# Row sums shared by columns between VectorE and GpSimd, in place of row sums on TensorE and VectorE

### Which function is being tuned?

```python
# r_inputs: (1024, 12500) f32, embeddings: (12500, 64) f32
out = jnp.matmul(inputs, embeddings)
s = jnp.sum(inputs, axis=-1, keepdims=True)
out = jnp.where(s > 0, out / s, jnp.zeros_like(out))
```

### Which lines change?

The data are packed part by part into one flat array: the head, ten body tiles of eight chunks and two of four (in a ring of four slots), tail tiles of 2, 2, 2, 1 and 1 chunks in buffers of their own, and the last chunk as two column halves, `near` (with the embedding) and `far`. TensorE no longer sums rows of single chunks. Each chunk's 1,024 columns are four quarters of 256: VectorE adds the first 172 columns of each quarter to `run_sum` in PSUM, GpSimd the other 84 to `total` in SBUF. VectorE's last two additions write `total`, and TensorE then sums `total` over the partitions, once.

```diff
-CHUNK_TILE = 4
-BODY = 22
-WIDE = 17
-SIZES = [CHUNK_TILE] * BODY + [2] * 3 + [1] * 3
-SLOTS = 9
+SLOTS = 4
+BODY_SIZE = 8
+SIZES = [8] * 10 + [4] * 2
+BODY = len(SIZES)
+TAIL = [2, 2, 2, 1, 1]
...
+    SHARE = 172
...
+        run_sum = ps("run_sum", [P, BATCH])
...
+            for n in range(BODY):
                 if n >= SLOTS:
                     sp.wait_ge(multiplied, n - SLOTS + 1)
-                    wait_added(sp, n - SLOTS)
-                at, size = HEAD_ROWS + P * sum(SIZES[:n]), SIZES[n]
-                sp.dma_start(slot(n)[:, 0:size, :],
-                             packed[at:at + P * size, :].rearrange("(p c) w -> p c w", c=size)
+                    sp.wait_ge(dve_added, added_count(n - SLOTS))
+                    sp.wait_ge(pool_added, added_count(n - SLOTS))
+                sp.dma_start(ring[n % SLOTS][:, 0:SIZES[n], :].rearrange("p c w -> p (c w)"), source(body[n])
                              ).then_inc(landed[n % SLOTS], 16)
+            for i in range(len(TAIL)):
+                sp.dma_start(tail_x[i][:].rearrange("p c w -> p (c w)"), source(tail[i])
+                             ).then_inc(tail_landed[i], 16)
+            sp.dma_start(near_x[:], source(near)).then_inc(near_landed, 16)
+            sp.dma_start(far_x[:], source(far)).then_inc(far_landed, 16)
...
+            def multiply_quarters(x, q, last=False):
+                for h in range(2):
+                    mm = nc.tensor.matmul(acc[DIM * h:DIM * (h + 1), QUARTER * q:QUARTER * (q + 1)],
+                                          near_x[:, HALF:HALF + DIM], x[:, QUARTER * h:QUARTER * (h + 1)],
+                                          start=False, stop=last)
                 return mm
...
+            for n in range(BODY):
+                pe.wait_ge(landed[n % SLOTS], 16 * (n // SLOTS + 1))
+                for c in range(SIZES[n]):
+                    mm = multiply(ring[n % SLOTS], c)
+                mm.then_inc(multiplied, 1)
...
+            pe.wait_ge(near_landed, 16)
+            multiply_quarters(near_x, 0)
+            pe.wait_ge(far_landed, 16)
+            multiply_quarters(far_x, 1, last=True).then_inc(product_ready, 1)
...
+            pe.wait_ge(pool_added, ADDITIONS)
+            pe.wait_ge(dve_added, ADDITIONS)
+            by_group = total[:].rearrange("p (h u g i) -> p g u h i", h=2, g=GROUPS, i=QUAD)
+            for g in range(GROUPS):
+                mm = nc.tensor.matmul(sum_ps[QUAD * g:QUAD * (g + 1), :], ones[:], by_group[:, g],
+                                      start=True, stop=True)
+            mm.then_inc(sums_ready, 1)
...
+            sums = quarters(run_sum[:])[:, :, 0:SHARE]
+            final = quarters(total[:])[:, :, 0:SHARE]
             done = 0
+
+            def add(x, k=P):
+                nonlocal done
+                dve.wait_ge(dve_added, done)
+                nc.vector.tensor_tensor(sums[0:k], sums[0:k], quarters(x)[:, :, 0:SHARE], ALU.add
+                                        ).then_inc(dve_added, 1)
+                done += 1
...
+            dve.wait_ge(near_landed, 16)
+            nc.vector.tensor_tensor(final[:, 0::2], sums[:, 0::2], quarters(near_x[:, 0:HALF])[:, :, 0:SHARE],
+                                    ALU.add).then_inc(dve_added, 1)
...
+            sums = quarters(total[:])[:, :, SHARE:QUARTER]
+            done = 0
+
+            def add(x, k=P):
+                nonlocal done
+                pool.wait_ge(pool_added, done)
+                nc.gpsimd.tensor_tensor(sums[0:k], sums[0:k], quarters(x)[:, :, SHARE:QUARTER], ALU.add
+                                        ).then_inc(pool_added, 1)
+                done += 1
```

More of the change, by code:

```diff
@@ L5, with layout, add @@
 P = 128
-CHUNK_TILE = 4
-BODY = 22
-WIDE = 17
-SIZES = [CHUNK_TILE] * BODY + [2] * 3 + [1] * 3
-HEAD_ROWS = 84
-SLOTS = 9
-ROWS = HEAD_ROWS + P * sum(SIZES)
+BUCKETS = 12500
+BATCH = 1024
+DIM = 64
+HALF = BATCH // 2
+QUARTER = HALF // 2
+WIDTH = BATCH + DIM
+FIRST_ROWS = BUCKETS % P
+SLOTS = 4
[3 more added lines that the diff above has]
+TAIL = [2, 2, 2, 1, 1]
+def layout():
+    parts, at = [], 0
+    def add(name, chunks, rows, width):
+        nonlocal at
+        parts.append((name, chunks, rows, width, at))
+        at += rows * width
+    add("head", 1, FIRST_ROWS, WIDTH)
+    for c in SIZES:
+        add("body", c, P, c * WIDTH)
+    for c in TAIL:
+        add("tail", c, P, c * WIDTH)
+    add("near", 1, P, HALF + DIM)
+    add("far", 1, P, HALF)
+    return parts, at
 def rec_kernel(nc: bass.Bass, packed: bass.AP, out: bass.AP):
@@ L27, in rec_kernel @@
     BLOCKS = BATCH // P
[L28 to L32, removed]
+    SHARE = 172
+    parts, _ = layout()
+    head, near, far = parts[0], parts[-2], parts[-1]
+    body = [p for p in parts if p[0] == "body"]
+    tail = [p for p in parts if p[0] == "tail"]
     ctx = ExitStack()
@@ L43, in sem @@
             return ctx.enter_context(nc.semaphore(name))
-        ring = [sb(f"ring{i}", [P, C, WIDTH]) for i in range(SLOTS)]
-        wide_sum = sb("wide_sum", [P, ADDED, BATCH])
-        tail_sum = sb("tail_sum", [P, BATCH])
+        ring = [sb(f"ring{j}", [P, BODY_SIZE, WIDTH]) for j in range(SLOTS)]
+        head_x = sb("head_x", [P, 1, WIDTH])
+        tail_x = [sb(f"tail_x{i}", [P, c, WIDTH]) for i, c in enumerate(TAIL)]
+        near_x = sb("near_x", [P, HALF + DIM])
+        far_x = sb("far_x", [P, HALF])
+        total = sb("total", [P, BATCH])
         ones = sb("ones", [P, QUAD])
@@ L69, in rec_kernel @@
         factor_zeroed = sem("factor_zeroed")
-        head_landed = sem("head_landed")
         product_ready = sem("product_ready")
-        sums_ready = sem("sums_ready")
         acc_copied = sem("acc_copied")
         flipped = sem("flipped")
+        sums_ready = sem("sums_ready")
         sums_turned = sem("sums_turned")
@@ L81, in rec_kernel @@
         block = ctx.enter_context(nc.Block())
[L83 to L110, removed]
+        def source(p):
+            _, _, rows, width, at = p
+            return packed[at:at + rows * width].rearrange("(p w) -> p w", w=width)
+        def added_count(n):
+            return sum(SIZES[:n + 1])
@@ L112, in _, with quarters @@
+        CHUNK_ADDITIONS = added_count(BODY - 1) + sum(TAIL)
+        ADDITIONS = CHUNK_ADDITIONS + 2
+        def quarters(x):
+            return x.rearrange("p (q w) -> p q w", w=QUARTER)
         @block.sync
         def _(sp):
-            sp.dma_start(head[0:HEAD_ROWS, 0, :], packed[0:HEAD_ROWS, :]).then_inc(head_landed, 16)
-            for n in range(TILES):
+            sp.dma_start(head_x[0:FIRST_ROWS, 0, :], source(head)).then_inc(head_landed, 16)
+            for n in range(BODY):
                 if n >= SLOTS:
@@ L129, in _, with multiply @@
         def _(pe):
-            def multiply(tile, c, k=P, first=False, last=False):
+            def multiply(tile, c, k=P, first=False):
                 for h in range(2):
                     mm = nc.tensor.matmul(acc[DIM * h:DIM * (h + 1), :], tile[0:k, c, BATCH:WIDTH],
-                                          tile[0:k, c, HALF * h:HALF * (h + 1)], start=first, stop=last)
+                                          tile[0:k, c, HALF * h:HALF * (h + 1)], start=first, stop=False)
                 return mm
[L136 to L141, removed]
-                return mm
@@ L144, in _ @@
-            pe.wait_ge(ones_ready, 1)
[L145 to L164, removed]
+            def multiply_quarters(x, q, last=False):
[3 more added lines that the diff above has]
+                                          start=False, stop=last)
+                return mm
@@ new lines, in _ @@
+            pe.wait_ge(head_landed, 16)
+            multiply(head_x, 0, FIRST_ROWS, first=True)
+            for n in range(BODY):
[3 more added lines that the diff above has]
+                mm.then_inc(multiplied, 1)
+            for i, size in enumerate(TAIL):
+                pe.wait_ge(tail_landed[i], 16)
+                for c in range(size):
+                    multiply(tail_x[i], c)
@@ L174, in _ @@
         def _(dve):
[L175 to L183, removed]
@@ L184, in _ @@
-            done = 0
[L185 to L195, removed]
+            sums = quarters(run_sum[:])[:, :, 0:SHARE]
@@ new lines, in _ @@
+            final = quarters(total[:])[:, :, 0:SHARE]
+            done = 0
+            def add(x, k=P):
[4 more added lines that the diff above has]
+                done += 1
+            dve.wait_ge(landed[0], 16)
+            nc.vector.tensor_tensor(sums, quarters(ring[0][:, 0, 0:BATCH])[:, :, 0:SHARE],
+                                    quarters(ring[0][:, 1, 0:BATCH])[:, :, 0:SHARE], ALU.add).then_inc(dve_added, 1)
@@ new lines, in _ @@
+            done = 1
+            dve.wait_ge(head_landed, 16)
+            add(head_x[0:FIRST_ROWS, 0, 0:BATCH], FIRST_ROWS)
+            for n in range(BODY):
+                if n:
+                    dve.wait_ge(landed[n % SLOTS], 16 * (n // SLOTS + 1))
```

(62 more changed lines are left out.)

16 lines of the change are left out of this document (8 added, 8 removed).

### Where does the old version spend its time?

One profiled execution on the slowest core, in us unless ns is written; L12 is line 12 of the kernel. 1 busy time (PEld: TensorE's weight loads), 2 busy tenths in 40 slices (PEclk: granted clock), 3 DMA queues, 4 the chain that ended last, 5 costly groups with the idle time before them and its releaser, 6 DMA issues.

```text
span 138.8 us, 1431 instructions
## 1 busy us (share of the span) xinstructions
PE 110.5 (80%) x636; PEld 31.9 (23%) x636; DVE 79.9 (58%) x42; ACT 1.9 (1%) x3; POOL 0.8 (1%) x8
## 2 busy tenths in 40 slices
PE   0709999779679779779779779779779989799990
PEld 0102223212213213213213213213213423222220
DVE  0000549549459459459459459459429559598813
ACT  3000000000000000000000000000000000000010
POOL 2000000000000000000000000000000000000000
PEclk9999999999999999999999999999999999999998
DMA  5999999999999999999999999999999999999502
GB/s 186 381 411 446 436 406 461 416 411 451 416 416 451 416 421 446 411 421 441 421 436 431 421 431 431 416 431 436 416 436 431 416 441 401 421 421 406 203 0 76
DMA packets 4425, 54.75 MB, mean 394 GB/s; under 512 B 495, under 2 KB 751, under 8 KB 1219
## 3 DMA queue, kind: packets, MB, share of 16 engines
q1 hardware_dynamic: 4274, 54.53, 93.0%
q10 hardware_dynamic: 144, 0.13, 0.3%
HBM read 54.40 MB, written 0.26 MB: 394 GB/s over the span
## 4 chain that ended last, share of the span: by engine, by line
DMA 78%; PE 17%; SPq 1%; DVE 1%; issue 0%; DVEq 0%
DMA ring<-in_packed_dram 78%; PE acc L132 14%; PE sum_ps L140 3%; SPq L120 1%; DVE turned L200 0%; SPq L114 0%; DVE result L212 0%; DVEq L35 0%; DVE inverse L203 0%; DVE factor L208 0%; DVE positive L204 0%; DVEq L207 0%
## 5 line engine op out<-in xcount | busy, mean ns | idle before, releaser
L132 PE MATMUL acc<-ring 128*64 128x512 f32 x388 | 91.3, 612 | 20.7 <-DMA ring<-in_packed_dram 20.7
L182 DVE TENSOR_TENSOR wide_sum<-wide_sum,ring 128x3072 f32<-128x3072 f32 x15 | 50.4, 3359 | 27.9 <-DMA ring<-in_packed_dram 27.9
L132 PEld LDWEIGHTS acc<-ring 128*64 128x64 f32 x388 | 26.1, 139 | 75.4 <-issue 43.7
L193 DVE TENSOR_TENSOR tail_sum<-tail_sum,ring 128x1024 f32<-128x1024 f32 x19 | 23.3, 1225 | 8.2 <-DMA ring<-in_packed_dram 7.4
L140 PE MATMUL sum_ps<-ring,ones 128*32 128x256 f32 x200 | 16.0, 391 | 0.0
L182 DVE TENSOR_TENSOR wide_sum<-ring 128x3072 f32<-128x3072 f32 x1 | 3.4, 3359 | 15.6 <-DMA ring<-in_packed_dram 15.6
L140 PEld LDWEIGHTS sum_ps<-ring,ones 128*32 128x32 f32 x200 | 3.9, 108 | 20.3 <-issue 20.3
L132 PE MATMUL acc<-head 84*64 84x512 f32 x4 | 2.0, 1080 | 4.2 <-DMA head<-in_packed_dram 4.2
L221 ACT COPY acc_sb<-acc 128x256 f32<-128x256 f32 x2 | 0.6, 375 | 132.2 <-PE acc L132 132.2
L193 DVE TENSOR_TENSOR tail_sum<-ring 128x1024 f32<-128x1024 f32 x1 | 1.2, 1225 | 1.8 <-DMA ring<-in_packed_dram 1.8
L200 DVE STREAM_TRANSPOSE turned<-sum_ps 128x256 f32<-128x256 f32 x1 | 0.5, 450 | 3.1 <-PE sum_ps L140 3.1
(11 more groups left out here) (11 smaller groups left out, 1.6 us busy)
## 6 DMA issues: line engine op xcount, KB each, us to landing
ring<-in_packed_dram SPq DMA_DIRECT2D x22, 2176.0 KB, 42.4
ring<-in_packed_dram SPq DMA_DIRECT2D x3, 1088.0 KB, 37.4
ring<-in_packed_dram SPq DMA_DIRECT2D x3, 544.0 KB, 27.2
head<-in_packed_dram SPq DMA_DIRECT2D x1, 357.0 KB
out_dram<-result SPq DMA_DIRECT2D x1, 128.0 KB, 1.8
out_dram<-result ACTq DMA_DIRECT2D x1, 128.0 KB, 1.8
```

The costliest lines, as they stand in the source:

```text
L132: mm = nc.tensor.matmul(acc[DIM * h:DIM * (h + 1), :], tile[0:k, c, BATCH:WIDTH], tile[0:k, c, HALF * h:HALF * (h + 1)], start=first, stop ...
L182: nc.vector.tensor_tensor(wide_sum[:], before, slot(n)[:, 0:ADDED, 0:BATCH], ALU.add).then_inc(wide_added, 1)
L193: nc.vector.tensor_tensor(tail_sum[:], before, slot(n)[:, c, 0:BATCH], ALU.add).then_inc(tail_added, 1)
```

### What were the times without the change?

| what | before |
|---|---|
| time, median of 3 (lowest to highest) | 140.88 us (140.72 to 141.04) |
| profiled execution: its time, its span | 140.69 us, 138.8 us |
| granted TensorE clock, mean | 0.997 |
| busy: TensorE, VectorE, GpSimd | 110.5, 79.9, 0.8 us |
| DMA: moved, mean over the span | 54.75 MB, 394 GB/s |
| DMA packets: all, under 2 KB | 4425, 751 |
| body tile, from issue to landing | 42.4 us |

### What was expected?

Bound first by the transfer, then by TensorE's remaining work; after the change by 25 additions on VectorE and GpSimd. Sums 0.8 us earlier and 0.2 us for longer runs: 140.9 - 1.0 = 139.9 us, 8 in 10 between 138.5 and 141.8 us.

### Did it help?

The edit hardly moved the run time (-0.3%).

| | time, median (lowest to highest) | ratio to before (95% interval) |
|---|---|---|
| before, 14 runs | 140.77 us (140.59 to 141.29) | |
| changed, 14 runs | 140.44 us (140.09 to 140.65) | 0.997 (0.9958 to 0.9981) |

The kernel is faster by 0.3%, 0.33 us by the medians; the forecast was 1.0 us. The profiled execution after took 140.09 us with a span of 138.3 us, against 140.69 and 138.8 us before. It is the fastest of its 14, so the two profiled executions lie 0.6 us apart (0.5 us by their spans) and not 0.33.

A forecast was written before the change was run, and what follows sets the result against it.

The forecast's parts named there:

- TensorE's backlog: At the end of the kernel before, TensorE stands about 3 us behind the data; without row sums it is through at 132.3 us.
- the 25 additions after the last eight-chunk tile: VectorE and GpSimd, about 0.95 us each from 109.5 us, end at 133.3 us; sums at 134.0 us, 0.8 us earlier.
- the transfer would give no more than 0.2 us: Load of the data: bytes and rate stay, 17 KB runs being near the engines' best; 0.2 us allowed for fewer, longer runs.
- The sum: Whole kernel: 140.9 - 1.0 = 139.9 us, from sums 0.8 us earlier and 0.2 us for longer runs.
- The way to the other side: GpSimd at 1.05 us a chunk ends its 25 additions at 135.8 us; kernel 142.5 us; slower was given 0.27.

### Why was the prediction right in its direction and wrong in its size?

The main cause of the measured outcome: the change puts one chain behind the data in place of another, and the new one is about 0.5 us longer, while the data come 0.7 to 1.0 us earlier. Before, TensorE's backlog of products and row sums ended at 134.8 us, 25.3 us after the data had come to the point where the last eight-chunk tile now ends (109.5 us: eight chunks of 1.30 us before the last body tile landed at 119.91 us). Now GpSimd sets the end: from the landing of the last eight-chunk tile at 108.49 us it adds 25 chunks in 25.0 us without one wait, until 133.53 us, and the sum over the partitions ends at 134.3 us, 25.8 us behind that landing. At 133.53 us the last data had been there for 2.5 us or more, and TensorE, done with its product at 131.57 us, had waited 2.1 us. Making each addition of GpSimd 68 ns longer, by giving it 92 of each quarter's 256 columns in place of 84, cost 1.7 us; letting it catch up, with four small body tiles at the end in place of two, brought the kernel to 138.92 us, 1.3% below the kernel before, with the same shares and the same bytes. The eight-chunk tiles themselves were no gain as placed: with 22 body tiles of four chunks, and so 13 chunks behind the last one, the kernel took 139.8 us, 0.7% below the kernel before, though its data came no earlier than there.

Point by point:

- That TensorE's backlog set the end before, and that it would be through sooner without the row sums: held. Its product came at 131.57 us against 134.26 us; 132.3 us had been forecast.
- That the 25 additions after the last eight-chunk tile would then set the end, and bring 0.8 us: the mechanism held, its size did not. This is the step that failed. GpSimd's addition was taken as equal to VectorE's, 0.95 us with the step to the next, and 25 of them as 23.75 us. It took 0.98 us (0.91 and 0.07), 0.06 us more at each change of tile, and the last chunk in two halves took 1.1 us; together 25.0 us, 1.2 us more than forecast. VectorE's own addition, 0.88 us, was priced right.
- That the transfer would give no more than 0.2 us, the runs of 17 KB (the bytes of one partition that lie together in memory) being long enough: missed as well, in the other direction. The last eight-chunk tile landed at 108.49 us where 109.5 us was forecast, and at 108.8 us in the traces of two kernels with the same loads and other shares. With each body tile loaded as two DMAs of half its chunks, so in runs of 17 KB again and 1.6 times the packets, it landed at 109.65 us, and the kernel took 141.04 us, 0.2% slower than before. With its eight-chunk tiles loaded in such pieces the change thus loses.
- The sum: 1.2 us more on GpSimd and 0.8 us more from the transfer leave 0.4 us less than the 1.0 us forecast, 0.6 us; the sums were taken 0.53 us earlier in the profiled executions, and the medians lie 0.33 us apart. That the kernel got faster at all with these tiles was therefore luck: the miss on GpSimd alone is larger than the whole gain that was forecast, and the transfer's unforeseen gain covered it.
- The way to the other side, GpSimd at 1.05 us an addition, named the right engine: at 1.05 us (0.98 and 0.07), with 92 columns, the kernel did end at 142.14 us, where that sentence had 142.5 us. It came that near as two misses cancelled: the tile landed 0.7 us earlier than forecast, and the 25 additions took 26.7 us in place of 26.3.

TensorE's lower granted clock, which the forecast had not seen coming, was not the cause. Over 14 runs its mean went from 0.900 to 0.972 with no such order in the times. It can be the next bound: with 80 columns on GpSimd the additions ended at 132.92 us, and TensorE, at its lower clock in the last eight-chunk tile, at 133.30 us.

The Trainium skill, GPSIMD Engine Reference, section 3.1 (Elementwise — side-by-side cycle accounting), has 4497 ns for a `tensor_tensor` addition of 2048 f32 elements, 2.2 ns an element. The trace agrees: from 168 to 336 elements the addition grows from 538 to 900 ns, 2.15 ns an element, above a fixed 0.18 us. By proportion alone the page's figure makes 0.74 us of 336 elements, an estimate that leaves that fixed part out.

### What carries over to other kernels?

Where an engine adds chunk after chunk nearly as fast as they arrive, its end is set by the last tile that it still had to wait for: count the chunks from there, with the step between dependent instructions, and make the last tiles smaller early enough that it waits again. An engine that the trace of before doesn't show at this work has no price there; the forecast should then carry its whole range, as a miss of 5% in 25 links moves the end by a microsecond. And where a transfer is busy from end to end, loading in fewer DMAs with runs longer than 17 KB was still worth 0.7 to 1.0 us here; but the larger tile that does it lengthens the backlog of the engine behind it, so it paid only with small tiles at the end (138.92 us, against 139.8 us with small tiles alone and 140.44 us as changed).

### What did the runs show of the hardware?

- The same bytes in fewer packets moved faster all along. With 22 small body tiles the load queue had 4418 packets, with nine large and four small ones 3122: 9 fewer for each of 16 DMA engines in each tile of eight chunks. Between 57 and 79 us of the traces eight chunks came every 10.32 us in one DMA, and every 10.39 to 10.40 us in two. Over the whole load the last body tile landed 0.98 us sooner with nine large tiles than with 22 small ones, for 81 packets less on an engine. An estimate from these: 8 to 12 ns of an engine for a packet. Kernels with the same loads landed up to 0.34 us apart, so a single pair of traces gives it no closer; whether the packet or the length of the run sets it was not told apart.
- A DMA into 64 partitions moved 209 GB/s where one into 128 moved 432, though its runs were as long and the next DMA, into the other 64, stood behind it in the queue. The Trainium skill, SBUF — State Buffer, Door 1: The DMA port swizzle, lets the partitions reached decide how many of 16 ports a DMA uses, and one half of the partitions reaches eight; the measured half rate agrees.
- After a wait of 3.2 us TensorE's eight chunks took 10.1 us, after one of 1.5 us 7.1 us. Two bursts of the changed kernel in the timeline:

```profile
35.00 10.09 PE L152 MATMUL acc<-ring 128*64 128x512 f32 x32 [3.23 <-DMA ring<-in_packed_dram]
46.58 7.09 PE L152 MATMUL acc<-ring 128*64 128x512 f32 x32 [1.49 <-DMA ring<-in_packed_dram]
```

  The page's clock row has 0.5 to 0.6 and 0.8 around such waits: larger tiles made longer waits, 3.2 us where 22 tiles of four chunks had 1.5 us, and part of the next tile then runs at the lower of the two levels. Not every such wait did so: with nine large tiles several bursts behind waits of 3.2 us took 7.1 us. TensorE had slack here, so it cost nothing as long as GpSimd was behind.
- VectorE's addition with its running sum in PSUM took 882 ns for 688 elements, what its additions in SBUF before the change give (1225 ns for 1,024 elements, 3359 ns for 3,072, so 1.04 ns an element above 0.16 us), and GpSimd's took 895 to 906 ns all through the stretch from 98 to 132 us, with VectorE at work beside it or through with its tile.
- GpSimd's first addition, of two loaded chunks, took 1.58 us; later ones of the same size, of a chunk to the running sum, took 0.90 us.
